# A graph attention layer with a routed expert layer on one core: the accumulator's first write, and how expert weights are addressed

### What does this kernel compute?

```python
def gnn(f, adj, Wq, Wk):                       # f = layernorm(x)
    Qn = f @ Wq.T / max(norm, 1e-4);  Kn = f @ Wk.T / max(norm, 1e-4)
    att = softmax(where(adj > 0, Kn @ Qn.T, -9e15), axis=1)
    prop = att @ f                             # rows without an edge keep f
    return 0.5 * prop + 0.5 * f

def ffn(f, Wg, bg, bias, W1, b1, W2, b2):
    vals, e = top_k(f @ Wg + bg + bias, 2)     # two experts for each row
    w = softmax(vals)
    h = relu(f @ W1[e] + b1[e])
    return sum over both experts of w * (h @ W2[e] + b2[e])

x = x + gnn(layernorm(x), adj, Wq, Wk)
x = x + ffn(layernorm(x), Wg, bg, bias, W1, b1, W2, b2)
```

### Which lines change?

The zero products and their operand `zero1` are dropped; the first product into each bank of `ps_o` in a chunk (`j == 0`, even `s`) has `start=True` instead, and the wait for `o_free` stands in `attend`, behind the wait for `el_ok`. VectorE writes a second table `owner_w` with the expert times 128, which TensorE loads; the weights, their loads and b1 are laid out by halves of the hidden size (half, expert, column) instead of by experts (expert, half, column), so that a slice is a fixed start plus the loaded value. W1, W2 and b1 are each loaded in two transfers by halves (W1, W2 and b1 had one each).

```diff
-        zero1 = sb("zero1", [1, 2 * D], F16)
+        owner_w = sb("owner_w", [1, M_T], I32)
 ...
-            sp.wait_ge(wff_in, 32)
+            sp.wait_ge(wff_in, 64)
             load_adj(0)
 ...
-                             (b1_in[:], b1.rearrange("e (b f) -> (e b) f", f=P))):
+                             (b1_in[0:E_N], b1[:, 0:P]), (b1_in[E_N:B], b1[:, P:F])):
                 act.dma_start(dst, src).then_inc(w_in, 16)
 ...
-            act.dma_start(w1_in[:].rearrange("p (e f) -> p e f", e=E_N),
-                          W1.rearrange("e d f -> d e f")).then_inc(wff_in, 16)
-            act.dma_start(w2_in[:].rearrange("p (g d) -> p g d", d=D),
-                          W2.rearrange("e (b f) d -> f (e b) d", f=P)).then_inc(wff_in, 16)
+            for b in range(FB):
+                act.dma_start(w1_in[:].rearrange("p (b e f) -> p b e f", b=FB, e=E_N)[:, b],
+                              W1.rearrange("e d (b f) -> d b e f", f=P)[:, b]).then_inc(wff_in, 16)
+            for b in range(FB):
+                act.dma_start(w2_in[:].rearrange("p (b e d) -> p b e d", b=FB, e=E_N)[:, b],
+                              W2.rearrange("e (b f) d -> f b e d", f=P)[:, b]).then_inc(wff_in, 16)
 ...
-                                      scale=1.0 / W_SCALE, bias=b1c[:, bass.ds(e * FB + f, 1)])
+                                      scale=1.0 / W_SCALE, bias=b1c[:, f * E_N:(f + 1) * E_N][:, bass.ds(e, 1)])
 ...
             def attend(n, p, u):
                 pe.wait_ge(el_ok, n + 1)
+                if p == 0 and n > 0:
+                    pe.wait_ge(o_free, n // S)
 ...
-                        M.matmul(ps_o[:, s, 0:D + 1], e_h[:, u, w], tile(xa, j), start=False, stop=False,
+                        M.matmul(ps_o[:, s, 0:D + 1], e_h[:, u, w], tile(xa, j),
+                                 start=(j == 0 and s % 2 == 0), stop=False,
                                  skip_group_check=True)
 ...
-                    owners.update(load_owners(mybir.EngineType.PE, BATCH_OF[m]))
+                    owners.update(load_owners(mybir.EngineType.PE, owner_w, BATCH_OF[m], (E_N - 1) * P))
 ...
-                    w = bass.ds((e * FB + f) * P, P)
+                    w = slice(f * E_N * P, (f + 1) * E_N * P)
+                    wh, wl = w1h[:, w][:, bass.ds(e, P)], w1l[:, w][:, bass.ds(e, P)]
 ...
-                M.matmul(o, ones3[:], b2_p[:, bass.ds(e, 1), :].rearrange("p a d -> p (a d)"),
+                M.matmul(o, ones3[:], b2_p[:].rearrange("p a d -> p (a d)")[:, bass.ds(e, P)],
 ...
-                    d = bass.ds((e * FB + f) * D, D)
+                    d = slice(f * E_N * D, (f + 1) * E_N * D)
+                    wh, wl = w2h[:, d][:, bass.ds(e, D)], w2l[:, d][:, bass.ds(e, D)]
 ...
-            def clear():
-                for s in range(0, SUB, 2):
-                    M.matmul(ps_o[:, s:s + 2, :], zero1[:, 0:P], zero1[:].unsqueeze(1).broadcast_to([1, 2, 2 * D]),
-                             start=True, stop=True, skip_group_check=True)
 ...
-                if p == 0:
-                    if c > 0:
-                        pe.wait_ge(o_free, c)
-                    clear()
 ...
-                V.tensor_scalar(owner[:, FIRST_TILE[g]:FIRST_TILE[g] + n_t], owner_f[:, 0:n_t], float(E_N - 1), None,
-                                ALU.min)
+                t = slice(FIRST_TILE[g], FIRST_TILE[g] + n_t)
+                V.tensor_scalar(owner[:, t], owner_f[:, 0:n_t], float(E_N - 1), None, ALU.min)
+                V.tensor_scalar(owner_w[:, t], owner_f[:, 0:n_t], float(E_N - 1), float(P), ALU.min, ALU.mult)
```

More of the change, by code:

```diff
@@ L351, in gnn_moe_layer, with load_owners @@
                     for g in range(len(GROUPS)) for k in range(0, TILES[g], 4)}
-        def load_owners(engine, ms):
+        def load_owners(engine, table, ms, most):
             _, values = nc.values_load_multi_w_load_instructions(
-                owner[0:1, ms[0]:ms[-1] + 1], engines=(engine,), min_val=0, max_val=E_N - 1,
+                table[0:1, ms[0]:ms[-1] + 1], engines=(engine,), min_val=0, max_val=most,
                 skip_runtime_bounds_check_because="the table is clamped where it is written")
@@ L456, in _ @@
             for m, v in ((ident, 0.0), (ident_h, 0.0), (ident_b, 0.0), (mask_i, 0.0), (half, -0.5),
-                         (least, LEAST), (ones3, 1.0), (zero1, 0.0)):
+                         (least, LEAST), (ones3, 1.0)):
                 nc.gpsimd.memset(m[:], v).then_inc(k_set, 1)
             nc.gpsimd.memset(xa[:, :, D:D + 1], 2.0).then_inc(k_set, 1)
-            pool.wait_ge(k_set, 9)
+            pool.wait_ge(k_set, 8)
             for m, v in ((ident, 1.0), (ident_h, 1.0), (ident_b, 1.0), (mask_i, MASK)):
@@ L635, in hidden @@
                 if m in BATCH_OF:
-                    own.update(load_owners(mybir.EngineType.Activation, BATCH_OF[m]))
+                    own.update(load_owners(mybir.EngineType.Activation, owner, BATCH_OF[m], E_N - 1))
                 e = own[m]
@@ L651, in weights_high @@
                     A.activation(wgh[:], wg[:], ACT.Copy, scale=W_SCALE)
-                    act.wait_ge(wff_in, 32)
+                    act.wait_ge(wff_in, 64)
                 A.activation(dst[:, r], src[:, r], ACT.Copy, scale=W_SCALE).then_inc(wff_h, 1)
@@ L712, in _ @@
                     A.activation(e_f[:, v, w], d_bank[p % 4], ACT.Relu, scale=1.0 / W_SCALE,
-                                 bias=b1c[:, p:p + 1]).then_inc(d_h, 1)
+                                 bias=b1c[:, f * E_N + e:f * E_N + e + 1]).then_inc(d_h, 1)
                     act.wait_ge(d_h, p + 1)
@@ L722, in _ @@
             pe.wait_ge(k_ok, 5)
-            pe.wait_ge(w_in, 3 * 16)
+            pe.wait_ge(w_in, 4 * 16)
             for k in range(2):
@@ L832, in hidden @@
                 for f in range(FB):
-                    w = bass.ds((e * FB + f) * P, P)
+                    w = slice(f * E_N * P, (f + 1) * E_N * P)
+                    wh, wl = w1h[:, w][:, bass.ds(e, P)], w1l[:, w][:, bass.ds(e, P)]
                     o = z[:, f * P:(f + 1) * P]
-                    M.matmul(o, w1h[:, w], hi, start=True, stop=False, skip_group_check=True)
-                    M.matmul(o, w1h[:, w], lo, start=False, stop=False, skip_group_check=True)
-                    mm = M.matmul(o, w1l[:, w], hi, start=False, stop=True, skip_group_check=True)
+                    M.matmul(o, wh, hi, start=True, stop=False, skip_group_check=True)
+                    M.matmul(o, wh, lo, start=False, stop=False, skip_group_check=True)
+                    mm = M.matmul(o, wl, hi, start=False, stop=True, skip_group_check=True)
                 mm.then_inc(z_ps, 1)
@@ L846, in project @@
                 o = ps_y[:, k, :]
-                M.matmul(o, ones3[:], b2_p[:, bass.ds(e, 1), :].rearrange("p a d -> p (a d)"),
+                M.matmul(o, ones3[:], b2_p[:].rearrange("p a d -> p (a d)")[:, bass.ds(e, P)],
                          start=True, stop=False, skip_group_check=True)
                 for f in range(FB):
-                    d = bass.ds((e * FB + f) * D, D)
+                    d = slice(f * E_N * D, (f + 1) * E_N * D)
+                    wh, wl = w2h[:, d][:, bass.ds(e, D)], w2l[:, d][:, bass.ds(e, D)]
                     w = slice(f * P, (f + 1) * P)
-                    M.matmul(o, h_h[:, m % 4, w], w2h[:, d], start=False, stop=False, skip_group_check=True)
-                    M.matmul(o, h_h[:, m % 4, w], w2l[:, d], start=False, stop=False, skip_group_check=True)
-                    mm = M.matmul(o, h_l[:, m % 4, w], w2h[:, d], start=False, stop=(f == FB - 1),
+                    M.matmul(o, h_h[:, m % 4, w], wh, start=False, stop=False, skip_group_check=True)
+                    M.matmul(o, h_h[:, m % 4, w], wl, start=False, stop=False, skip_group_check=True)
+                    mm = M.matmul(o, h_l[:, m % 4, w], wh, start=False, stop=(f == FB - 1),
                                   skip_group_check=True)
@@ L862, in dense_hidden @@
                     o = d_bank[p % 4]
-                    w, ch = slice(p * P, (p + 1) * P), slice(LAST * CH, (LAST + 1) * CH)
+                    w = slice((f * E_N + e) * P, (f * E_N + e + 1) * P)
+                    ch = slice(LAST * CH, (LAST + 1) * CH)
                     M.matmul(o, w1h[:, w], x2h[:, ch], start=True, stop=False)
@@ L877, in dense_project @@
                     pe.wait_ge(d_hl, p + 1)
-                    d = slice(p * D, (p + 1) * D)
+                    d = slice((f * E_N + e) * D, (f * E_N + e + 1) * D)
                     for s in range(SUB):
```

### What did one profiled run look like?

How to read it: one execution, slowest core, us unless ns; L and a number is a source line. 1 busy time by engine, 2 the same in 40 slices (tenths; PEclk the granted TensorE clock), 3 DMA queues, 4 the chain that set the end, 5 groups by cost and what they waited for, 6 DMA issues and landing times.

```text
span 638.2 us, 18074 instructions
## 1 busy us (share of the span) xinstructions
PE 569.3 (89%) x6773; PEld 436.3 (68%) x6871; DVE 491.9 (77%) x1133; ACT 430.6 (67%) x745; POOL 202.5 (32%) x186
## 2 busy tenths in 40 slices
PE   2565899999999997999999999999999998888884
PEld 1354577777777775777777777777777786765553
DVE  6999577787697875768787878787878877676587
ACT  2576798677777764777777677777776775655573
POOL 4787000020020383001102774202027743505440
PEclk9879799999999998999999999999999998999998
DMA  9700666884454444454544655544445512223431
GB/s 255 281 1 2 198 193 208 286 251 140 161 206 163 150 173 175 150 166 150 166 162 146 210 192 179 182 150 167 162 146 204 195 40 80 79 68 92 112 85 51
DMA packets 64645, 98.60 MB, mean 154 GB/s; under 512 B 4120, under 2 KB 45872, under 8 KB 64560
## 3 DMA queue, kind: packets, MB, share of 16 engines
q1 hardware_dynamic: 58592, 87.83, 41.3%
q0 software_dynamic: 3584, 7.35, 3.9%
q10 hardware_dynamic: 2384, 2.26, 1.3%
HBM read 80.63 MB, written 16.78 MB: 153 GB/s over the span
## 4 chain that ended last, share of the span: by engine, by line
PE 67%; issue 10%; DVE 10%; DVEq 5%; ACT 4%; POOL 4%; DMA 1%; ACTq 0%
PE ps_s L746 9%; PE ps_o L802 8%; PE ps_o L806 8%; PE ps_o L804 8%; PE ps_s L741 7%; PE ps_s L744 7%; PE ps_s L745 4%; POOL xs_rows L533 3%; PE ps_y L852 2%; PE ps_y L847 2%; PE ps_z L835 2%; PE ps_y L853 1%; PE ps_t L817 1%; PE ps_y L854 1%; DVE base L1335 1%
## 5 line engine op out<-in xcount | busy, mean ns | idle before, releaser
L620 ACT ACTIVATE e_f<-ps_s 128x512 f32<-128x512 f32 x256 | 152.4, 597 | 102.9 <-PE ps_s L746 100.7
L1115 DVE TENSOR_TENSOR e_l<-e_f,e_h 128x1024 bf16<-128x1024 f32 x128 | 159.5, 1246 | 76.8 <-ACT e_h L622 72.5
L806 PE MATMUL ps_o<-xa,e_l 128*128 128x129 f16 x1024 | 182.6, 222 | 0.0
L802 PE MATMUL ps_o<-xa,e_h 128*128 128x129 f16 x1024 | 182.4, 222 | 0.0
L804 PE MATMUL ps_o<-xl,e_h 128*128 128x128 bf16 x1024 | 182.2, 220 | 0.0
L622 ACT ACTIVATE e_h<-e_f 128x1024 f16<-128x1024 f32 x128 | 135.3, 1057 | 4.0
L802 PEld LDWEIGHTS ps_o<-xa,e_h 128*128 128x128 f16 x1024 | 100.6, 98 | 8.3 <-issue 2.5
L804 PEld LDWEIGHTS ps_o<-xl,e_h 128*128 128x128 f16 x1024 | 101.1, 99 | 5.9
L741 PE MATMUL ps_s<-mask_i,noedge 128*128 128x128 bf16 x1024 | 100.0, 221 | 3.1 <-ACT kqh L596 2.4
L533 POOL DMA_INDIRECT xs_rows<-w_in,idx x56 | 66.1, 1180 | 115.7 <-issue 115.7
L746 PE MATMUL ps_s<-kqh,kql 128*128 128x512 f16 x256 | 97.8, 382 | 5.1 <-issue 0.2
(11 more groups left out here) (211 smaller groups left out, 1035.4 us busy)
## 6 DMA issues: line engine op xcount, KB each, us to landing
adj_in<-in_adj_dram SPq DMA_DIRECT2D x32, 2048.0 KB, 8.9
xs_rows<-xs SPq DMA_DIRECT2D x18, 256.0 KB, 9.0
xs<-xs_rows SPq DMA_DIRECT2D x18, 256.0 KB, 3.0
ys_rows<-w_in SPq DMA_DIRECT2D x18, 256.0 KB, 2.5
base<-in_x_dram SPq DMA_DIRECT2D x4, 512.0 KB, 7.0
out_dram<-base SPq DMA_DIRECT2D x8, 256.0 KB, 2.6
w_in<-in_L_ffn_W_dram ACTq DMA_DIRECT2D x1, 1024.0 KB, 9.3
xs_rows<-w_in,idx POOLq DMA_INDIRECT x56
```

The lines of the kernel that those rows point to most:

```text
L620: A.activation(e_f[:, n % 2, b * CH:(b + 1) * CH], ps_s[:, v % 3, :], ACT.Exp, scale=SC).then_inc(e_ok, 1)
L802: M.matmul(ps_o[:, s, 0:D + 1], e_h[:, u, w], tile(xa, j), start=False, stop=False, skip_group_check=True)
L806: mm = M.matmul(ps_o[:, s, 0:D + 1], e_l[:, u, w], tile(xa, j), start=False, stop=True, skip_group_check=True)
L1115: V.tensor_tensor(e_l[:, u], e_f[:, n % 2], e_h[:, u], ALU.subtract).then_inc(el_ok, 1)
```

### How fast was the old version?

| | before |
|---|---|
| time, median of three runs | 642.45 us |
| the profiled execution's own time | 639.96 us |
| its span in the profile | 638.2 us |
| TensorE matmuls, busy | 569.3 us (89%) |
| VectorE / ScalarE / GpSimd, busy | 491.9 / 430.6 / 202.5 us |
| the same, 400 to 515 us of the span: TensorE | 112.25 of 115 us |
| 515 to 562 us / 562 to 603 us: TensorE | 41.98 of 47 / 33.59 of 41 us |
| zero products (`clear`): number, mean duration | 16, 379 ns |
| TensorE idle before the clears until VectorE had read the accumulator | 1.6 us over three of the eight |
| W1 load, from issue to landing | 1024 KB, 9.3 us |
| adjacency load, from issue to landing (32 of them) | 2048 KB, 8.9 us |

### What did the forecast say?

TensorE was taken to set the time from 66 to about 515 us. Clears -4.0, expert offsets -0.8 and a later start +0.5 summed to -4.3 us, so 638.2 us, between 636.0 and 641.2.

### Faster or slower?

The kernel needs nearly the same time, 0.43% less.

The kernel takes 637.64 us after the change (median of 20 runs, 634.72 to 640.57) and 640.29 us before it (20 runs, 638.57 to 642.94). The ratio is 0.9957, with a 95% interval from 0.9938 to 0.9975: by the ratio the kernel is faster by 2.75 us, between 1.6 and 4.0. The granted clock doesn't carry this: its mean over the runs is 0.978 after and, in the 19 runs of the kernel before that went with the experiments, 0.977.

A forecast was written before the change was run, and what follows sets the result against it.

The forecast's parts named there:

- The clears: Zero products at chunk starts in TensorE's stream: eight, seven on the chain that ended last, 0.53 to 0.6 us each, about 4.0.
- One of the eight swallowed: Between 175.15 and 294.04 us, TensorE's 3.8 us wait for the second layer norm behind the row scatter swallows one clear's gain.
- The shorter address arithmetic for the expert slices: Expert offsets on TensorE: 0.8 us saved, nearly all in the tail behind 515 us, nothing in the dense stage.
- A later start: At the start: one more bias load, two more weight loads and W1 in halved pieces delay the adjacency loads, costing 0.5 us.
- The strongest way to a slower kernel: At the start: W1's 9.3 us load doubles, adjacency loads come 9.3 us later, about 647.5 us; slower by over 0.3%: 0.05.

### Why was the prediction right, and which step was off?

The forecast was 638.2 us and faster; measured are 637.64 us. That the two times are so close is in part luck. The forecast took 4.3 us off a time of 642.45 us, the median of three runs, and over 20 runs the kernel before takes 640.29. The gain itself is 2.65 us between the medians, so 1.6 us less than forecast; taken off 640.29, the same 4.3 us would have given 636.0.

**The main cause.** The gain comes from the zero products that no longer stand in TensorE's stream. With them alone removed, the kernel took 637.28 us against 640.26 (ratio 0.9942, 3.7 us); with all the rest of the change and the zero products kept, 640.40 us against 640.26. The whole change is worth 2.65 us, less than its first part alone, though the intervals overlap; in the traces its weight loads hold ScalarE at the start and put off VectorE's first adjacency conversion by 2.1 us.

**The clears (the zero products at each chunk's start), said to be worth 0.53 to 0.6 us each: about right.** The trace of the kernel with them alone removed shows 0.44 to 0.64 us at each of the seven later boundaries and about 0.5 us at the first, 4.4 us in all.

**One of the eight swallowed, in chunk 3, where TensorE waits 3.8 us behind the row scatter: wrong in place, and too little.** That wait is 3.8 us after the change too, since the scatter moved with TensorE and the gain of that chunk stayed. Two gains, those of chunks 5 and 7, were given back for the most part. In chunk 5 the first expert tile waits until VectorE has read the transposed rows out of PSUM, the end of a chain of row scatter, norm, transposes and split that began a chunk earlier. Before the change this chain and TensorE arrived together, at 376.68 and 376.75 us. VectorE's last instruction of the chain, and the wait of the expert tile on the chain that ended last, in the kernel before:

```profile
375.99 0.68 DVE L1199 TENSOR_TENSOR kql<-ps_z,kqh 128x512 bf16<-128x512 f32 x1
```

```profile
376.75 1.26 issue
```

After it VectorE is done at 375.27 us, 1.4 us earlier, but TensorE is 1.85 us earlier and waits for the difference; the 1.3 us in which TensorE loads the experts of its next tiles into registers follow in both. In the kernel with only the zero products removed, 0.5 us went this way in chunk 5 and 0.56 in chunk 7. The net of the zero products is then 3.3 us, where 4.0 had been put. The forecast had counted which of them stood on the chain that ended last. Such a chain shows what arrived last, not by how little the others were ahead, and here it was 0.07 us.

**The shorter address arithmetic for the expert slices, said to be worth 0.8 us, nearly all in the tail behind 515 us: right.** The number of address operations on TensorE's queue is the same, but they are shorter (55 to 44 ns for a W1 slice, 51 to 32 ns for the b2 slice). Where the queue runs ahead they cost nothing: from chunk 0 to chunk 7 the kernel with everything but the clears kept its distance to 0.12 us. The stretch from the last attention step to the first dense product became 0.4 to 0.5 us shorter. The first tile of the last group came 0.3 to 0.4 us sooner: TensorE waited 2.2 us for it in the three profiled kernels with the new addresses, and 2.6 us in the four without.

**A later start, put at 0.5 us: this is the step that failed.** It was thought of as time for the loads of the weights, which the adjacency loads wait for. The adjacency loads were issued only 0.4 us later, and the weight loads landed 9.3 us behind their issue (median of four), as W1 had before. What grew is the time that ScalarE spends on issuing: 6.05 us for W2 in two transfers instead of 0.88 in one. ScalarE's queue carries its own first work too, so the table load moved from 6.17 to 11.80 us, used up 3 us of slack, and put off VectorE's first conversion by 2.1 us, in two waits of 1.40 and 0.65 us for ScalarE. Issued by SyncE, the same four transfers left that conversion at 27.77 us (27.95 before), though the adjacency loads were issued 0.6 us later than before, and the kernel took 635.5 us. It isn't the number of transfers: W1 in four and W2 in one gave a table load at 7.74 us. It goes with the packets, 2384 on that queue before and 4976 after, since W1 went from packets of 1024 bytes to 512 and W2 from 2048 to 512. Of these two, the size alone doesn't do it: W1's halves, in packets of 512 bytes but first on the queue, took 0.45 and 0.60 us.

**The sum.** From the parts as measured in the traces: -3.3 us for the zero products, +2.1 for the start, -0.8 for the addresses make -2.0 us, inside the measured -1.6 to -4.0. In the profiled execution only 1.3 us of the 2.1 were left at the first attention product, and with them the sum is -2.8. The rest had come back behind the fourth adjacency conversion, in a stretch with a granted clock of 0.88 after the change and 0.76 before; whether that is so in most executions is open. So the start costs between 1.3 and 2.1 us by these traces, and 2.3 us in the one with the zero products kept.

**The strongest way to a slower kernel, W1's load taking twice as long (647.5 us): didn't happen.** W1's halves and W2's together were in only 0.4 us later, by the issue of the adjacency loads that wait for them. The danger lay beside it, in the engine that issues them.

The cause of one difference between the two profiles is open. Between the attention steps 123 and 124 the one before needs 5.6 us and the one after 4.0. From 540 to 545 us the kernel before had a mean granted clock of 0.83 of full speed, so part of the time 1.2 GHz instead of 2.4, after TensorE had waited 2.6 us for the first tile of the last group; the one after had 1.00, with a wait of 2.2 us at the same place. The wait's length doesn't decide it: with the zero products kept and all the rest of the change, the wait was 2.2 us too and the clock fell. From 534 to 543 us the clock was 0.81 in all five profiled kernels that lack a part of the change, and 1.00 in the two that have all of it (as made, and with the weight loads issued by SyncE). Whether the change makes this dip rarer isn't shown by one profile of each; the mean clock over the runs is nearly the same, 0.978 and 0.977. Either way it is a reason why one pair of profiles, 5.2 us apart, overstates the gain.

### What carries over to other kernels?

A product that only writes zeros into an accumulator costs its full columns in a saturated TensorE stream, plus about 0.1 us in front of a pair of them and 0.1 us behind it where the operand has one row (0.63 us for the pair at the last chunk boundary here); the start flag on the first real product takes its place. The Trainium skill (PSUM — Partial Sum Buffer, section "The four PSUM rules") says that the flag acts on the whole bank of 2 KiB, not on the written columns, so only the first product into each bank may carry it, as with `s % 2 == 0` here; no run here tries it otherwise.

When a layout is changed to make addresses cheap, count the packets of the loads that fill it and look at whose queue issues them. If that engine has work on the start's critical path, give the loads to one that has none, and price the issue, not only the landing (here 6.05 us of ScalarE's time against 0.4 us later adjacency loads).

Price a saving by each stage's second-latest arrival too: a gain of 0.6 us per chunk met a chain that had been only 0.07 us ahead of TensorE, and went into a wait for it.

### What did the hardware show that was not expected?

The time in which ScalarE is held by issuing loads isn't proportional to their number. With 2384 and 2432 packets on its queue each weight transfer took 0.46 to 0.88 us; with 3952 packets the two halves of W2 took 4.14 us together, and with 4976 they took 6.05 and 6.62. ScalarE came free at about 6.1, 7.7, 9.7 and 11.8 to 12.4 us. From 2432 to 3952 packets that is 1.3 ns for each packet more, and from 3952 to 4976 it is 2.1 to 2.7; the blocks stand in the last transfers, not in the first, whose halves of W1 took 0.5 us each in both. SyncE, which had issued 2 MB of x ahead of them, took 3.94 and 3.58 us for the two halves of W1 and the two of W2. That points to a queue that fills up, but no run here shows one.

A matmul whose stationary operand has few rows leaves gaps in the stream. Around the one-row zero products the starts were 0.31 us (in front) and, for two of them and what followed, 0.53 us apart, where full ones would have made it 0.21 and 0.43. The expert tiles' three-row bias product shows the same: 0.15 to 0.16 us before and behind it, where products of that size are 0.06 us apart.
